# A vision tower on one core: the scan's state sums in four column groups of TensorE, its broadcast load in one DMA per pair of steps, and a layer norm whose roots are taken on a 128x74 tile

## The chip, the cores and the metric

The kernel runs on 1 core of a Trainium2 chip. It is written engine by engine: TensorE (PE), VectorE (DVE), ScalarE (ACT) and GpSimd (POOL) each have an instruction list with waits on semaphores, and SyncE (SP) issues nearly all DMAs. The metric is the device time of one execution in microseconds.

## The reference, cut to what matters

16 images become 37 tokens each (36 patches and a class token) of 192 features, 592 tokens in all. Five blocks follow each other, each needing the whole of the one before it: tokens, scan, mixture of experts 0, attention, mixture of experts 1. The scan block, where most of the change lies, computes

```
xz = x @ W_in;  xp, z = split(xz)                  # 384 channels each
Bm, Cm = split(xp @ W_x)                           # 64 states each
dt = softplus(xp @ W_dt + b_dt);  A = -exp(A_log)
for t in 37 tokens:                                # for each image, channel d, state n
    h = exp(dt[t, d] * A[n]) * h + dt[t, d] * x[t, d] * B[t, n]
    y[t, d] = sum over n of h[d, n] * C[t, n]
y = (y + xp * D) * silu(z);  out = y @ W_out
```

A layer norm, (x - mean) / sqrt(var + eps) over the 192 features of a token, stands at six places: at the end of the tokens block, at the head of the scan, of both mixtures and of the attention, and once more at the attention's end.

## The kernel before, in words

**Scan.** Features lie on partitions (96 at a time), tokens along the free dimension. For the recurrence the layout is another: partition u*64+n holds state n of channel half u (u = 0, 1), and one *step* n (there are `ALL` = 16 images x 8 steps = 128) treats 24 channels of each half over the 37 tokens, so 128x888 elements. A step passes through four engines:

- PE `spread` (L611) writes dt, kept as three bfloat16 parts in 12 rows, over the 64 state partitions of each half into one of three pairs of PSUM banks; it may be at most two scans ahead (L607).
- ACT (L687) takes exp(dt*A) in PSUM.
- POOL (L711) multiplies `xs`, dt*x repeated on the 64 state partitions of a half, by B, in place.
- DVE (L732) runs the recurrence as one scan instruction over the 888 elements, into `hs`, double-buffered by image.

`xs` has room for the 8 steps of one image, in four pairs j. dt*x is stored to `x_rows` in DRAM once, ahead of the loop, and read back by `load_x(b, j)` (L577 to L583): two DMAs, one for each half u, each of which reads 2*888 numbers of one DRAM row and writes them to 64 partitions. `load_x(b, j)` waits until both scans of pair j of the image before are done (L597). The 12 rows of dt go the same way through `bc_rows`: `store(b)` (L568), then `load(b)` (L574), two DMAs of 12 rows each. All of these are issued by SP, in the order written at L585 to L598: ahead of the loop two stores and all eight loads of x of image 0.

The sum over states is on PE, `sums` (L621): for each of the 37 tokens t one matmul of the 128x192 states of that token with a 128x74 window of `c_diag`, zero but for the columns t and 37+t, which hold C of the two halves; all 37 accumulate into one 74x192 tile. They are dealt out over the eight steps of the next image, 4 or 5 a step, the last five in step 0 of the image after it. ACT copies the sum out (`copy_y`, L679), PE transposes it (`turn_y`, L631), DVE adds it to `yT` (`take_y`, L723), POOL multiplies by silu(z) (`gate_y`, L702). After the loop, PE does the sums of image 15, then both halves of the output projection (`project_out`, L641), between which it turns image 15; DVE adds to `h` (L741).

**Layer norm.** `layer_norm_pe`, `_act`, `_dve` (L65 to L100) treat the tokens in two pieces of 296 (288 in the tokens block). A matmul with a 96x96 matrix of 1/192 gives the mean on every partition; DVE subtracts it (L91), ACT squares (L82), a second matmul gives the variance, again on all 96 partitions; ACT takes the root (L85), DVE the reciprocal (L96) and the product (L98), both on 96x296 a piece.

## Time and profile before

| | |
|---|---|
| three runs | 862.32, 866.6, 867.06 us; median 866.6 |
| the profiled execution, its own time | 861.81 us |
| its span, first to last instruction | 860.1 us |
| mean granted TensorE clock | 0.906 of full speed |
| busy, share of the span | PE 80%, DVE 60%, POOL 50%, ACT 39% |
| DMA | 85.74 MB, 100 GB/s over the span |

How to read it: the blocks are separated in time, each has its own limit, and a share over the whole span mixes them. PE and PEld are TensorE's matmuls and weight loads. A name with a q (SPq, PEq) is an engine's instruction queue: there, a wait or the issue of a DMA. A float32 matmul is two records in the trace. The DMA share is that of the core's 16 DMA engines; it can pass 1.00 a little in short stretches, as a transfer counts where it starts.

### The profile page before, as it was taken

The numbers are of one execution on the slowest core, as the hardware profiler recorded it, in microseconds if no ns is written. First come the engines' busy times: TensorE is split into PE (matmuls) and PEld (weight loads), VectorE is DVE, ScalarE is ACT, GpSimd is POOL, SyncE is SP. The second block draws the span as 40 slices with busy tenths as digits, with TensorE's granted clock in tenths as the row PEclk, the third lists the DMA queues.
The fourth block names the chain that finished last, engine by engine and source line by source line (L and its number), as shares of the span: only waits on it lengthen the run. The fifth ranks groups of instructions, "written<-read, shape, count | busy, mean of one in ns | idle before, by whom it ended". The sixth has DMA issues, their size and how long they took to land. (4 is left out here: it accounts for less than half of the span.)

```text
span 860.1 us, 11524 instructions
## 1 busy us (share of the span) xinstructions
PE 691.2 (80%) x4451; PEld 535.6 (62%) x4451; DVE 515.8 (60%) x594; ACT 334.4 (39%) x474; POOL 428.3 (50%) x308
## 2 busy tenths in 40 slices
PE   1849900699888998999993789999997887569997
PEld 1525600366555665666762679999984665349996
DVE  5065731988888998999816776553213565375542
ACT  1430331455444544455305433454402334346340
POOL 0030417687888888899717444455505011045541
PEclk9989955599999999999996789999996999869997
DMA  4040178999999999999407004230002000041200
GB/s 114 1 84 3 22 63 159 195 211 216 220 215 213 213 226 223 221 226 230 97 6 216 8 1 129 66 92 0 1 1 28 1 1 3 0 116 50 80 14 21
DMA packets 60466, 85.74 MB, mean 100 GB/s; under 512 B 35448, under 2 KB 49316, under 8 KB 60420
## 3 DMA queue, kind: packets, MB, share of 16 engines
q1 hardware_dynamic: 59344, 84.43, 45.7%
q10 hardware_dynamic: 1076, 0.68, 0.3%
q8 instruction: 31, 0.51, 0.3%
q14 instruction: 15, 0.12, 0.1%
HBM read 82.36 MB, written 2.73 MB: 99 GB/s over the span
## 5 line engine op out<-in xcount | busy, mean ns | idle before, releaser
L732 DVE TENSOR_TENSOR_SCAN hs<-PS,xs 128x888 f32<-128x888 f32 x128 | 248.6, 1992 | 60.8 <-ACT PS L687 32.4
L711 POOL TENSOR_TENSOR xs<-xs,bb 128x888 f32<-128x888 f32 x128 | 243.0, 1921 | 61.2 <-DMA xs<-x_rows 60.2
L621 PE MATMUL PS<-hs,c_diag 128*74 128x192 f32 x1184 | 224.7, 338 | 0.0
L621 PEld LDWEIGHTS PS<-hs,c_diag 128*74 128x74 f32 x1184 | 165.8, 148 | 42.5 <-issue 24.1
L687 ACT ACTIVATE PS<-PS,a_neg 128x864 f32<-128x864 f32 x128 | 123.5, 966 | 149.8 <-PE PS L611 148.5
L1201 POOL TENSOR_TENSOR moe_hid_lo<-moe_hid,moe_hid_hi 128x592 fp32r<-128x592 f32 x72 | 109.3, 1542 | 114.8 <-ACT moe_hid_hi L1373 114.6
L611 PE MATMUL PS<-rows_bc,sel 12*128 12x512 bf16 (+1 forms) x256 | 52.0, 378 | 65.3 <-DMA rows_bc<-bc_rows 36.8
L1246 PE MATMUL PS<-moe_x_hi,moe_w_hi 128*128 128x296 f32 x288 | 89.9, 322 | 16.1 <-issue 14.3
L1263 PE MATMUL PS<-moe_w_hi,moe_hid_hi 128*128 128x192 f32 (+1 forms) x360 | 97.5, 271 | 0.9 <-DVE moe_gT L1488 0.9
L1263 PE MATMUL PS<-moe_w_lo,moe_hid_hi 128*128 128x192 f32 (+1 forms) x360 | 97.4, 271 | 0.0
L1379 ACT ACTIVATE moe_hid<-PS,VB 128x592 f32<-128x592 f32 x72 | 54.3, 756 | 110.4 <-PE PS L1246 101.7
L1263 PE MATMUL PS<-moe_w_hi,moe_hid_lo 128*128 128x192 f32 (+1 forms) x360 | 97.2, 270 | 0.0
L1246 PE MATMUL PS<-moe_x_lo,moe_w_hi 128*128 128x296 f32 x288 | 86.8, 313 | 0.0
L1502 DVE SCALAR_TENSOR_TENSOR moe_acc<-PS,moe_gate,moe_acc 128x192 f32<-128x192 f32 (+1 forms) x70 | 26.4, 413 | 99.8 <-PE PS L1263 99.7
L611 PEld LDWEIGHTS PS<-rows_bc,sel 12*128 12x128 bf16 x256 | 12.5, 92 | 104.2 <-DVE hs L732 42.9
L1246 PEld LDWEIGHTS PS<-moe_x_hi,moe_w_hi 128*128 128x128 f32 x288 | 58.1, 202 | 18.2 <-issue 14.4
L1263 PEld LDWEIGHTS PS<-moe_w_hi,moe_hid_hi 128*128 128x128 f32 (+1 forms) x360 | 66.2, 184 | 1.3 <-DVE moe_gT L1488 1.2
L1263 PEld LDWEIGHTS PS<-moe_w_hi,moe_hid_lo 128*128 128x128 f32 (+1 forms) x360 | 66.1, 184 | 0.0
L1263 PEld LDWEIGHTS PS<-moe_w_lo,moe_hid_hi 128*128 128x128 f32 (+1 forms) x360 | 66.1, 184 | 0.0
L1246 PEld LDWEIGHTS PS<-moe_x_lo,moe_w_hi 128*128 128x128 f32 x288 | 58.0, 201 | 0.0
L1373 ACT CAST moe_hid_hi<-moe_hid 128x592 fp32r<-128x592 f32 x72 | 47.3, 679 | 0.0
L1246 PE MATMUL PS<-moe_x_hi,moe_w_lo 128*128 128x296 f32 x144 | 45.2, 314 | 0.0
(234 smaller groups left out, 823.1 us busy)
## 6 DMA issues: line engine op xcount, KB each, us to landing
xs<-x_rows SPq DMA_DIRECT2D x128, 444.0 KB, 9.7
moe_w<-in_L_ffn_w SPq DMA_DIRECT2D x8, 576.0 KB, 5.4
moe_w<-in_L_ffn_w SPq DMA_DIRECT2D x8, 384.0 KB, 3.4
moe_w<-in_L_ffn_w SPq DMA_DIRECT2D x16, 192.0 KB, 4.0
rows_bc<-bc_rows SPq DMA_DIRECT2D x32, 83.2 KB
moe_w<-in_L_ffn_W SPq DMA_DIRECT2D x8, 288.0 KB, 3.1
img<-in_x SPq DMA_DIRECT2D x3, 576.0 KB, 7.2
moe_w<-in_L_ffn_W SPq DMA_DIRECT2D x8, 192.0 KB, 2.5
```

The costliest lines, as they stand in the source:

```text
L611: mm = pe.matmul(decay_ps(n)[:, x0:x1], sel[r, c // (STEPS // 2), :], rows[r, b % 2, at + x0:at + x1], start=True, stop=True)
L621: mm = pe.matmul(bank(6 + b % 2)[0:2 * T, 0:DI // 2], c_diag[:, b % 2, 2 * T * t:2 * T * (t + 1)], hs[:, b % 2, :, t, :], start=(t == 0), ...
L687: act.activation(d, d, ACT.Exp, scale=a_neg[:, 0:1]).then_inc(s_da, 1)
L711: pool.tensor_tensor(x, x, bb[:, b % 2, :].unsqueeze(1).to_broadcast([128, GRP, T]), ALU.mult).then_inc(s_u, 1)
L732: dve.tensor_tensor_scan(hs[:, b % 2, :, :, c].rearrange("p f t -> p (f t)"), decay_ps(n), xs[:, c, :], 0.0, ALU.mult, ALU.add).then_inc(s ...
L1201: pool.tensor_tensor(hid_p[s][1][:, m, :], hid[(s * MC + m) % 3][:, :], hid_p[s][0][:, m, :].bitcast(F32), ALU.subtract).then_inc(s_hlo, 1)
L1246: mm = pe.matmul(bank(2 * ((s * MC + m) % 2) + p)[:, 0:b - a], w, x, start=(n == 0), stop=(n == 4))
L1263: mm = pe.matmul(bank(4 + j)[0:c, (i % 2) * D:(i % 2 + 1) * D], hid_p[s][hi][:, m, i * 128:i * 128 + c], w2_p[s][wi][:, m, :], start=(n == ...
L1373: act.copy(hid_p[s][0][:, m, :], hid[(s * MC + m) % 3][:, :]).then_inc(s_hhi, 1)
L1379: act.activation(hid[(s * MC + m) % 3][:, :].rearrange("p (i f) -> p i f", i=2), pair(2 * ((s * MC + m) % 2)), gelu, bias=VB[:, bass.ds(ro ...
L1502: a = dve.scalar_tensor_tensor(acc[0:c, i, :], o, gs, acc[0:c, i, :], ALU.mult, ALU.add)
```

## The change

- `load_x` is one DMA for both halves: it writes all 128 partitions, and its source counts 2 rows of DRAM (step: one half), each repeated 64 times, of 2*888 numbers. The wait on `s_x` goes from 32 to 16 an image.
- The order of SP's first issues: store 0, the first pair of x, store 1, then the first rows of dt, then the other three pairs of x.
- `sums`: the 37 tokens are dealt over four groups q of ten (the last of seven), token t = 10q + i. Each matmul has a 128x32 window of `c_diag` and writes partitions 32q to 32q+31 (columns i and 10+i of the window hold C of the two halves). Ten rounds i of four matmuls (three rounds of three) go into steps 1 to 4 of the next image, 3, 3, 2 and 2 rounds. `copy_y`, `turn_y`, `take_y` of an image move to steps 5, 5 and 6 of the next image, `copy_c` to step 2, `gate_y` to step 0 two images on. `take_y` is two instructions of 96x80.
- After the loop, the first half of the output projection comes ahead of the sums of image 15.
- Layer norm: the two pieces are interleaved over the tokens, in four blocks j of 74 (72) each; the variance is taken with 96x32 weights, block j on partitions 32j to 32j+31, so that a piece is a 128x74 tile; root and reciprocal run on that, and four matmuls with one row of ones each write the reciprocal on 96 partitions in PSUM, from where DVE multiplies. The scan's first projection waits for both pieces.

```diff
-def layer_norm_pe(pe, s, x, sq, over, mean_ps, var_ps, pieces):
-
-    for p, (a, b) in enumerate(pieces):
+def piece(x, width, p):
+
+    return x[:, :, 0:width].rearrange("p k (j q i) -> p k j q i", j=4, q=2)[:, :, :, p, :]
+
+
+def rstd_spread(s, width, p):
+
+    q = width // 8
+    return s["PS"][:, 4 * (1 - p) * BANK:4 * (2 - p) * BANK].rearrange("p (j f) -> p j f", j=4)[0:P, :, 0:q]
+
+
+def layer_norm_pe(pe, s, x, sq, over, width):
+    n, q = width // 2, width // 8
+    for p in range(2):
         for k in range(K):
-            mm = pe.matmul(mean_ps[p][0:P, 0:b - a], over, x[:, k, a:b], start=(k == 0), stop=(k == K - 1))
+            mm = pe.matmul(s["bank"](p)[0:P, 0:n], over, piece(x, width, p)[:, k], start=(k == 0), stop=(k == K - 1))
         mm.then_inc(s["mean"], 1)
-    for p, (a, b) in enumerate(pieces):
+    for p in range(2):
         pe.wait_ge(s["squared"], s["base"] + p + 1)
         for k in range(K):
-            mm = pe.matmul(var_ps[p][0:P, 0:b - a], over, sq[:, k, a:b], start=(k == 0), stop=(k == K - 1))
+            for j in range(4):
+                mm = pe.matmul(s["bank"](2 + p)[32 * j:32 * (j + 1), 0:q], over[:, 0:32], piece(sq, width, p)[:, k, j],
+                               start=(k == 0), stop=(k == K - 1))
         mm.then_inc(s["var"], 1)
-
-
-def layer_norm_act(act, s, xc, sq, std, eps, var_ps, pieces):
+    for p in range(2):
+        pe.wait_ge(s["rstd"], s["base"] + p + 1)
+        for j in range(4):
+            r = slice(32 * j, 32 * (j + 1))
+            mm = pe.matmul(rstd_spread(s, width, p)[:, j, :], s["first_row"][r, :], s["rstd_q"][r, p, 0:q],
+                           start=True, stop=True)
+        mm.then_inc(s["spread"], 1)
+
+
+def layer_norm_act(act, s, xc, sq, eps, width):
     act.activation(s["first"][:, :], eps[:, :], ACT.Sqrt)
-    for p, (a, b) in enumerate(pieces):
+    for p in range(2):
         act.wait_ge(s["centred"], s["base"] + p + 1)
-        act.activation(sq[:, :, a:b], xc[:, :, a:b], ACT.Square).then_inc(s["squared"], 1)
-    for p, (a, b) in enumerate(pieces):
+        act.activation(piece(sq, width, p), piece(xc, width, p), ACT.Square).then_inc(s["squared"], 1)
+    for p in range(2):
         act.wait_ge(s["var"], s["base"] + p + 1)
-        act.activation(std[:, a:b], var_ps[p][0:P, 0:b - a], ACT.Sqrt, bias=eps).then_inc(s["std"], 1)
-
-
-def layer_norm_dve(dve, s, x, xc, std, out, mean_ps, pieces):
-    for p, (a, b) in enumerate(pieces):
+        act.activation(s["rstd_q"][:, p, 0:width // 8], s["bank"](2 + p)[:, 0:width // 8], ACT.Sqrt,
+                       bias=eps[:, :]).then_inc(s["std"], 1)
+
+
+def layer_norm_dve(dve, s, x, xc, out, width):
+    n, q = width // 2, width // 8
+    for p in range(2):
         dve.wait_ge(s["mean"], s["base"] + p + 1)
-        dve.tensor_tensor(xc[:, :, a:b], x[:, :, a:b],
-                          mean_ps[p][0:P, 0:b - a].unsqueeze(1).to_broadcast([P, K, b - a]),
+        mean = s["bank"](p)[0:P, 0:n].rearrange("p (j i) -> p j i", j=4)
+        dve.tensor_tensor(piece(xc, width, p), piece(x, width, p), mean.unsqueeze(1).to_broadcast([P, K, 4, q]),
                           ALU.subtract).then_inc(s["centred"], 1)
-    for p, (a, b) in enumerate(pieces):
+    for p in range(2):
         dve.wait_ge(s["std"], s["base"] + p + 1)
-        dve.reciprocal(std[:, a:b], std[:, a:b]).then_inc(s["rstd"], 1)
-        dve.wait_ge(s["rstd"], s["base"] + p + 1)
-        dve.tensor_tensor(out[:, :, a:b], xc[:, :, a:b],
-                          std[:, a:b].unsqueeze(1).to_broadcast([P, K, b - a]),
+        dve.reciprocal(s["rstd_q"][:, p, 0:q], s["rstd_q"][:, p, 0:q]).then_inc(s["rstd"], 1)
+    for p in range(2):
+        dve.wait_ge(s["spread"], s["base"] + p + 1)
+        dve.tensor_tensor(piece(out, width, p), piece(xc, width, p),
+                          rstd_spread(s, width, p).unsqueeze(1).to_broadcast([P, K, 4, q]),
                           ALU.mult).then_inc(s["out"], 1)
...
-        std = sb("std", [P, TOK])
-        norm = dict(layer_norm_sems(sem), first=sb("first_sqrt", [P, 1]))
+        first_row = sb("first_row", [128, P])
+        norm = dict(layer_norm_sems(sem), first=sb("first_sqrt", [128, 1]), rstd_q=sb("rstd_q", [128, 2, TOK // 8]),
+                    first_row=first_row, PS=PS, bank=bank)
 
...
+                pool.memset(first_row[:, :], 0.0).then_inc(s_const, 1)
+                pool.wait_ge(s_const, 5)
+                for j in range(4):
+                    pool.memset(first_row[32 * j:32 * j + 1, :], 1.0).then_inc(s_const, 1)
+                pool.wait_ge(s_const, 9)
...
+    CG, CT = 4, 10
+    TP = CG * CT
+    TILES = CT * 33
...
-        Cs = sb("Cs", [128, TOK])
-
-        c_diag = sb("c_diag", [128, 2, T * (2 * T + 1) + T])
+        Cs = sb("Cs", [128, TOK + TP - T])
+
+        c_diag = sb("c_diag", [128, 2, CG * TILES])
...
-                    pe.wait_ge(L["std"], L["base"] + 2)
+                    pe.wait_ge(L["out"], L["base"] + 2)
                     for p, (a, b) in enumerate(HALVES):
-                        pe.wait_ge(L["out"], L["base"] + p + 1)
...
-                    for u in range(2):
-                        src = x_d[b, 2 * u:2 * u + 2].rearrange("m p t -> (m p t)")[at:at + 2 * COLS]
-                        sp.dma_start(xs[u * NS:(u + 1) * NS, 2 * j:2 * j + 2, :].rearrange("p s f -> p (s f)"),
-                                     src.partition_broadcast(NS)).then_inc(s_x[j], 16)
+                    src = x_d[b].rearrange("(u m) p t -> u (m p t)", u=2)[:, at:at + 2 * COLS]
+                    sp.dma_start(xs[:, 2 * j:2 * j + 2, :].rearrange("p s f -> p (s f)"),
+                                 src.unsqueeze(1).to_broadcast([2, NS, 2 * COLS])).then_inc(s_x[j], 16)
 
                 store(0)
+                load_x(0, 0)
                 store(1)
-                for j in range(STEPS // 2):
-                    load_x(0, j)
                 for b in range(B):
                     sp.wait_ge(s_wr[b % 2], 16 * (b // 2 + 1))
                     from_one(sp, s_pdt, STEPS * (b - 1))
                     load(b)
+                    if b == 0:
+                        for j in range(1, STEPS // 2):
+                            load_x(0, j)
                     if b + 2 < B:
                         store(b + 2)
...
-                    for t in range(first, last):
-                        mm = pe.matmul(bank(6 + b % 2)[0:2 * T, 0:DI // 2],
-                                       c_diag[:, b % 2, 2 * T * t:2 * T * (t + 1)], hs[:, b % 2, :, t, :],
-                                       start=(t == 0), stop=(t == T - 1))
-                    if last == T:
+                    for i in range(first, last):
+                        for q in range(CG):
+                            t = q * CT + i
+                            if t < T:
+                                at = q * TILES + 32 * i
+                                mm = pe.matmul(bank(6 + b % 2)[32 * q:32 * q + 32, 0:DI // 2],
+                                               c_diag[:, b % 2, at:at + 32], hs[:, b % 2, :, t, :],
+                                               start=(i == 0), stop=(i == CT - 1 or t == T - 1))
+                    if last == CT:
                         mm.then_inc(s_y, 1)
 
...
-                        mm = pe.transpose(bank(6 + b % 2)[0:P, 256 + c * 2 * T:256 + (c + 1) * 2 * T],
-                                          y_tok[:, b % 2, c * P:(c + 1) * P], ident[0:2 * T, 0:2 * T])
+                        mm = pe.transpose(bank(6 + b % 2)[0:P, 256 + c * 128:256 + (c + 1) * 128],
+                                          y_tok[:, b % 2, c * P:(c + 1) * P], ident[:, :])
...
-                    if c == 0 and b >= 2:
-                        sums(b - 2, share[STEPS - 1], T)
-                    if c == 2 and b >= 2:
-                        turn_y(b - 2)
-                    if c >= 1 and b >= 1:
-                        sums(b - 1, share[c - 1], share[c])
-                sums(B - 2, share[STEPS - 1], T)
-                turn_y(B - 2)
-                sums(B - 1, 0, T)
+                    if b >= 1 and 1 <= c < len(ROUNDS):
+                        sums(b - 1, ROUNDS[c - 1], ROUNDS[c])
+                    if b >= 1 and c == 5:
+                        turn_y(b - 1)
                 pe.wait_ge(s_wout, 16)
-                project_out(0, B // 2)
+                pe.wait_ge(s_sc, ALL - 2)
+                project_out(0, B // 2, 2 * ((ALL - 3) % 3))
+                sums(B - 1, 0, CT)
                 turn_y(B - 1)
-                project_out(1, B)
+                project_out(1, B, 2 * ((ALL - 2) % 3))
 
             @block.scalar
...
-                        diag = c_diag[u * NS:(u + 1) * NS, b % 2, u * T:u * T + T * (2 * T + 1)]
-                        act.copy(diag.rearrange("p (t x) -> p t x", x=2 * T + 1)[:, :, 0],
-                                 Cs[u * NS:(u + 1) * NS, b * T:(b + 1) * T]).then_inc(s_cb, 1)
+                        diag = c_diag[u * NS:(u + 1) * NS, b % 2, :].rearrange("p (t x) -> p t x", x=33)
+                        act.copy(diag[:, :, u * CT],
+                                 Cs[u * NS:(u + 1) * NS, b * T:b * T + TP]).then_inc(s_cb, 1)
...
-                    if c == 1 and b >= 2:
-                        copy_y(b - 2)
-                    if c == 4:
+                    if c == 5 and b >= 1:
+                        copy_y(b - 1)
+                    if c == 2:
                         copy_c(b)
                         if b + 1 < B:
                             copy_b(b + 1)
-                copy_y(B - 2)
                 copy_y(B - 1)
 
...
-                    if c == STEPS - 1 and b >= 2:
+                    if c == 0 and b >= 2:
                         gate_y(b - 2)
...
-                    o = yT[:, :, b * T:(b + 1) * T].rearrange("p (u c) t -> p u c t", u=2)
-                    dve.tensor_tensor(o, bank(6 + b % 2)[0:P, 256:256 + 4 * T].rearrange("p (c u t) -> p u c t", c=2, u=2),
-                                      o, ALU.add).then_inc(s_yd, 1)
+                    for u in range(2):
+                        o = yT[:, 2 * u:2 * u + 2, b * T:b * T + TP].rearrange("p c (q i) -> p c q i", i=CT)
+                        y = bank(6 + b % 2)[0:P, 256:512].rearrange("p (c q x) -> p c q x", c=2, q=CG)
+                        add = dve.tensor_tensor(o, y[:, :, :, u * CT:(u + 1) * CT], o, ALU.add)
+                    add.then_inc(s_yd, 1)
 
...
-                    if c == 4 and b >= 2:
-                        take_y(b - 2)
-                take_y(B - 2)
+                    if c == 6 and b >= 1:
+                        take_y(b - 1)
+
+                def add_out(p, first_bank):
+                    dve.wait_ge(s_po, p + 1)
+                    a, b = HALVES[p]
+                    dve.tensor_tensor(h[:, :, a:b], h[:, :, a:b], halves(bank(first_bank, 2))[0:P, :, 0:b - a], ALU.add)
+
+                add_out(0, 2 * ((ALL - 3) % 3))
                 take_y(B - 1)
-                for p, (a, b) in enumerate(HALVES):
-                    dve.wait_ge(s_po, p + 1)
-                    for m in range(K):
-                        dve.tensor_tensor(h[:, m, a:b], h[:, m, a:b], bank(2 * m + p)[0:P, 0:b - a], ALU.add)
+                add_out(1, 2 * ((ALL - 2) % 3))
 
```

## Rows read from the trace of the kernel before

**Rows 1.** Busy time by stretch; header above, then clock and DMA.

```profile
core 0: us, PE busy (x) PEld busy (x) DVE busy (x) ACT busy (x) POOL busy (x), PEclk, DMA share, GB/s
...
120.00:147.00 27.00, 1.45 (x6) 0.38 (x6) 0.04 (x1) 2.54 (x4) 14.01 (x8) 0.50 0.91 160
147.00:427.00 280.00, 251.00 (x1391) 168.96 (x1392) 250.19 (x142) 137.99 (x189) 235.44 (x135) 0.94 0.98 208
```

**Rows 2.** Costliest groups of the page, part 5, of the scan.

```profile
L732 DVE TENSOR_TENSOR_SCAN hs<-PS,xs 128x888 f32<-128x888 f32 x128 | 248.6, 1992 | 60.8 <-ACT PS L687 32.4
L711 POOL TENSOR_TENSOR xs<-xs,bb 128x888 f32<-128x888 f32 x128 | 243.0, 1921 | 61.2 <-DMA xs<-x_rows 60.2
L621 PE MATMUL PS<-hs,c_diag 128*74 128x192 f32 x1184 | 224.7, 338 | 0.0
```

**Rows 3.** Waits, whole span: who for whom, us, times, longest.

```profile
POOL xs L711 <- DMA xs<-x_rows: 60.2, 46, 18.2
...
PE PS L611 <- DMA rows_bc<-bc_rows: 36.8, 1, 36.8
...
DVE hs L732 <- POOL xs L711: 17.8, 14, 2.6
```

**Rows 4.** DMA issues of the page, part 6: KB each, median us to landing.

```profile
xs<-x_rows SPq DMA_DIRECT2D x128, 444.0 KB, 9.7
...
rows_bc<-bc_rows SPq DMA_DIRECT2D x32, 83.2 KB
```

**Rows 5.** Stretches of DMA, columns as in the first group.

```profile
122.00:123.00 1.00, 0.00 (x0) 0.00 (x0) 0.00 (x0) 0.00 (x0) 0.00 (x0) 0.50 0.98 100
463.00:464.00 1.00, 1.00 (x6) 1.00 (x7) 0.00 (x0) 1.00 (x2) 0.87 (x1) 0.50 0.91 344
300.00:350.00 50.00, 44.98 (x250) 30.57 (x250) 44.15 (x25) 24.28 (x34) 44.25 (x26) 0.97 1.03 224
12.30:13.20 0.90, 0.86 (x5) 0.68 (x5) 0.90 (x4) 0.00 (x0) 0.00 (x0) 1.00 0.14 46
```

**Rows 6.** Order of time, 4 to 8 us: ScalarE's queue issues DMAs.

```profile
4.53 0.28 ACTq L213 DMA_DIRECT2D rows<-in_L_tok_pos_embedding  x1
...
6.32 1.44 ACTq L224 DMA_DIRECT2D wl<-in_L_tok_W_lin  x3
```

**Rows 7.** Order of time, 120 to 147 us: the scan's start.

```profile
120.44 0.95 SPq L568 DMA_DIRECT2D bc_rows<-parts  x2
...
121.43 7.13 SPq L582 DMA_DIRECT2D xs<-x_rows  x8
128.61 0.96 SPq L574 DMA_DIRECT2D rows_bc<-bc_rows  x2
...
146.96 2.01 DVE L732 TENSOR_TENSOR_SCAN hs<-PS,xs 128x888 f32<-128x888 f32 x1 [31.73 <-ACT PS L687]
```

**Rows 8.** Order of time on PE, 424 to 450 us: after the last scan.

```profile
426.93 12.19 PE L621 MATMUL PS<-hs,c_diag 128*74 128x192 f32 x74
...
444.22 4.23 PE L641 MATMUL PS<-yT,w_out 96*96 96x296 f32 x16 [0.98 <-POOL yT L702]
```

**Rows 9.** Order of time on DVE, the same stretch.

```profile
422.42 3.88 DVE L732 TENSOR_TENSOR_SCAN hs<-PS,xs 128x888 f32<-128x888 f32 x2
...
448.49 0.83 DVE L741 TENSOR_TENSOR h<-h,PS 96x296 f32<-96x296 f32 x2 [4.16 <-PE PS L641]
```

**Rows 10.** Order of time on DVE, 740 to 752 us: a layer norm.

```profile
743.80 2.00 DVE L96 RECIPROCAL std<-std 96x296 f32<-96x296 f32 x1 [1.60 <-ACT std L85]
...
748.55 0.77 DVE L98 TENSOR_TENSOR y_att<-xc,std 96x592 f32<-96x592 f32 x1
750.27 1.54 DVE L1003 TENSOR_TENSOR h<-h,y_att 96x592 f32<-96x592 f32 x2 [0.95 <-ACT y_att L954]
```

**Rows 11.** Groups by shape: times, busy us, mean ns, idle before.

```profile
L96 DVE RECIPROCAL std<-std 96x296 f32<-96x296 f32 x10 | 20.0, 1995 | 6.7 <-ACT std L85 6.7
...
L886 PE MATMUL PS<-pT,v_att 37*32 37x37 f32 x384 | 6.0, 199 | 4.9 <-ACT pT L931 4.9
```

More of the change, by code:

```diff
@@ L280, in _ @@
                 pe.wait_ge(s_y0, 4)
-                layer_norm_pe(pe, L, y0, sq, over[:, :], [bank(0), bank(1)], [bank(2), bank(3)], pieces)
+                layer_norm_pe(pe, L, y0, sq, over[:, :], NP)
             @block.vector
@@ L319, in build_scan_block @@
     pair = g["pair"]
[L320 removed]
+    xn, xc, sq = (g[n] for n in ("xn", "xc", "sq"))
     GRP = P // 4
@@ L471, in _ @@
                     act.wait_ge(s_pj, 10)
-                    act.copy(halves(Cs[:, :]), pair(2)).then_inc(s_eva, 1)
+                    act.copy(halves(Cs[:, 0:TOK]), pair(2)).then_inc(s_eva, 1)
                     def first_parts(m):
@@ L553, in build_scan_block @@
         ALL = B * STEPS
-        share = [T * s // STEPS for s in range(STEPS + 1)]
+        ROUNDS = (0, 3, 6, 8, CT)
         def decay_ps(n):
```

60 lines of the change are left out of this document (30 added, 30 removed).

## The prediction

> **What bounds the kernel now.** I read first the busy time by stretch: the blocks follow each other, and the scan's loop, 147 to 427 us, is a third of the span. In it PE is busy 251 of 280 us, DVE 250, POOL 235, and the DMA share is 0.98 [rows 1]. So four things run near their limit at once and I need the price of a step on each. DVE: 128 scans of 1.99 us, 255 us; POOL: 128 products of 1.92 us [rows 2]. PE: 37 sums an image; the 74 records after the last scan take 12.19 us, 0.33 us a matmul [rows 8], 12.2 us an image of about 17.5. DMA: 128 loads of x, 444.0 KB each, 58.2 MB in all [rows 4], move at 224 GB/s with the engines full [rows 5]: 260 us. The loop lasts from 146.96 [rows 7] to the end of the last scan, 422.42 + 3.88 = 426.3 us [rows 9], 279 us: 24 us above DVE's own work, spread over small waits of DVE for POOL and of POOL for x [rows 3]. Ahead of it nothing scans until 147: the first rows of dt are issued at 128.61, behind eight loads of x, and PE waits 36.8 us for them [rows 3, 7].
>
> But does it use all? Look at 12.3 to 13.2 us: the share stands at 0.14 with 46 GB/s [rows 5]. Two engines of 16 would give 0.125. What is in flight then is the end of the three loads of `wl`, 128 rows each, queued behind a dozen small loads of `rows`, most of 2 or 4 rows, and one of 74 (2 times 37) [rows 6]. Had those been dealt evenly, all 16 queues would end together. Two end 0.9 us late, which is what the small transfers put ahead of them: a transfer with two rows, or twice 37, goes to the same two engines. The new load of x writes 128 rows, but its source counts 2 rows outermost, each 64 times; it can be cut in 16 only if the cut goes by the destination. No transfer of before has a count of 2 on one side and 128 on the other, so the trace leaves that open; a cut must be one that both sides can make, and on the source's side I see only two pieces. I forecast two engines.
>
> The Trainium skill (DMA: Bandwidth & Descriptors, Why a DMA increments its semaphore by 16 and not by 1) says the engine count is the largest up to 16 that divides the slowest count above one of both sides, here 2; its Rules for kernel authors warn of a leading broadcast dimension. By that rule the time would be the 1740 us below, by a cut along the destination the 812 of the first rival; the stretch at 0.14 agrees with the rule as far as two rows go.
>
> **The change part by part, on two engines.**
> - *x loads.* 64 of 0.91 MB. Two engines move 46 GB/s [rows 5]; two at the weight loads' speed, 47. These packets are 7.1 KB against the 0.8 KB of `wl`, so the fixed part of each weighs less: I take 50, an estimate. 58.2 MB / 50 GB/s = 1164 us. Bounds: 46 GB/s gives 1265; 54 (an estimate for the larger packets, as far above 50 as 46 is below) 1078; the speed of an engine in the x loads themselves, 13.6 each if it was the repeated source and not the partitions, 2140 us.
> - *dt rows.* They share those queues: a load is 12 rows of 6.9 KB, twice, so two rows an engine, 0.6 us; a store is 5.2 KB an engine at 100/(16*0.98) = 6.4 GB/s [rows 5], 0.8 us. 16 * 1.4 = 22 us.
> - *Depth.* Load j of an image may go when both scans of j are done; three pairs are still queued by then, over 50 us of transfers, so the queues never run dry and latency costs nothing.
> - *Start and end of the loop.* The first x load follows one store and not two, and the tokens block ends 2.5 us earlier (below): first bytes at about 120 us. After the last landing: two products and a scan, 2*1.92 + 1.99 = 5.8 us [rows 2]. The last scan ends at 120 + 1164 + 22 + 6 = 1312, against 426.3: +886 us.
> - *State sums.* Ten rounds for 37 matmuls. That matmuls in different column groups overlap, rows show: the attention's 192 of 37 columns take 6.0 us, 31 ns each [rows 11], where 0.33 us for 192 columns [rows 8] scales to 64. A round is taken at one matmul, 0.33 us, 3.3 us an image. Inside the loop that is worth nothing, PE being idle for most of 73 us an image. Its moved `copy_y`, `turn_y`, `take_y`, `gate_y` and the second `take_y` likewise lie under the DMA wait.
> - *After the last scan.* Before: sums until 439.1, copy, turn, add and gate until 444.2, projection 4.2, add 0.9 [rows 8, 9]: 23.0 us to 449.3. Now one projection half is done earlier. PE will be near its lower clock, 0.50 as in the idle stretch before the loop [rows 1], so rounds 6.6, chain 5.1, projection 8.4, add 0.9: 21. -2 us.
> - *Layer norms.* Two reciprocals of 2.0 us stand in series, 743.80 to 748.5 [rows 10]; on 74 columns each is 0.5, an estimate by columns. Saved: 3.0, and 0.2 on each root; added: a matmul hop to PE and back, about 0.7 for the last piece. 2.5 us a norm. Bounds: 0.5 (the hop costs 1 us on each, the interleaved views slow DVE by a fifth) and 3.5. It counts at four places (tokens, attention twice, mixture 1): at the scan the projection waits for weights anyway, at mixture 0 ScalarE is still casting weights. One lies ahead of the loop: 3 * 2.5 = -7.5 us here.
> - *First rows ahead of x.* Worth 14 us on 16 engines, nothing here: the first image is bound by x.
>
> Sum: 860.1 + 886 - 2 - 7.5 = 1737 us of span; the profiled run took 1.7 us more than its span, 861.8, which is 0.6% under the median 866.6, inside the runs' own spread. Forecast **1740 us**; its own range, 1640 to 1850, comes from 54 and 46 GB/s.
>
> **The rivals.**
> - *All 16 engines take part (the other side).* If the cut goes by the 128 destination rows, a pair takes 0.91/344 = 2.6 us, 10.6 of about 16.5 us an image, and x stops binding. Then DVE binds: 128 * 1.99 + 16 * 0.5 = 263 against 279, -16. First scan: only one pair (2.6 us) and not four (3.6 MB at 224, 16 us) lies ahead of the rows, -14. Tail at full clock: 3.3 + 5.1 + 4.2 + 0.9 = 13.5 against 23.0, -9.5. Norms -10. 861.8 - 49.5 = **812 us**, 800 to 845. For it: the weight loads' speed to 128 partitions, and nothing in the trace that forbids it. It decides from 9 engines on: 9 * 25 = 225 GB/s is what x gets now.
> - *Two engines at the x loads' own speed.* 27 GB/s: 2140 + 22 us of transfers, 1740 + 976 = **2720 us**. Against it: two-engine traffic shows 46.
> - *16 engines, but column groups do not overlap.* Then steps 1 and 2 hold twelve matmuls in series, 4.0 + 0.4 us each, steps 3 and 4 2.7 and 2.4: an image 21.9 us, 350 for 263, and 9 more in the tail: **910 us**. Against it: the 31 ns.
> - *Gains cancel*, within 0.5% of now: would need 9 or so engines.
>
> **How the numbers follow.** Two engines at about 23 to 27 GB/s: 0.55; two (or few) slower still: 0.07; 16 engines with the gains: 0.32; 16 without overlap: 0.03; no change: 0.03. Faster by over 0.5% 0.32, the same 0.03, slower 0.65; 0.5% is about what a measurement of this kernel tells from nothing. To hold 8 in 10 the range must span both signs: 806 to 1850.
>
> **What would show it.** On the profile after: DMA share about 0.13 to 0.2 through the loop at 46 to 54 GB/s, x landing after 50 us or more, POOL waiting on x for over 900 us, scans evenly in pairs 18 us apart; then the first part is right. If the share is 0.6 at 210 GB/s with DVE over 95% busy, the destination sets the cut, and I was wrong there. Right or wrong apart from that: 37 sums in 3.3 us at full clock after the last scan, reciprocals of 0.5 us, no wait of PE for dt rows beyond some 15 us.

## The result, and the profile after

| | |
|---|---|
| before, 4 runs beside it | 865.89 us median (862.32 to 867.06) |
| after, 4 runs | **1688.14 us** median (1685.04 to 1690.78) |
| after / before | 1.9505, 95% interval 1.9447 to 1.9563 |
| after, the profiled execution | 1689.56 us, span 1687.6 us, mean granted clock 0.622 |

The time nearly doubles, 3% below the 1740 us forecast. Every ratio here leaves out executions more than 1.5% above the fastest of their kernel, so it can differ a little from the quotient of the medians. The page's strips of 40 slices (DMA share in tenths, GB/s) and its rows for the scan and its products, of after:

```profile
span 1687.6 us, 11961 instructions
...
DMA  2241111111111111111111111111104031010220
GB/s 58 45 32 56 54 57 53 56 53 57 57 53 57 53 57 57 52 56 53 56 56 53 57 53 57 54 54 56 53 41 117 1 99 47 1 15 2 60 66 18
...
L767 DVE TENSOR_TENSOR_SCAN hs<-PS,xs 128x888 f32<-128x888 f32 x128 | 252.9, 1999 | 894.3 <-POOL xs L744 863.2
L744 POOL TENSOR_TENSOR xs<-xs,bb 128x888 f32<-128x888 f32 x128 | 242.7, 1913 | 901.0 <-DMA xs<-x_rows 901.0
```

POOL waits 901.0 us for x, for 60.2 before [rows 3], and DVE 863.2 us for POOL; both work as long as before in the sum. 901.0 - 60.2 = 841 us of new waiting stand against 827.5 us of longer span. The strip shows why no engine is busy: 26 of the 40 slices, the loop's, stand at 0.1 of the DMA engines and 52 to 57 GB/s, where the share over the loop before is 0.98 [rows 1]. By stretch of after (start to end, busy time of PE, PEld, DVE, ACT and POOL, granted clock, DMA share, GB/s): the scan's start, the loop, its end and one steady stretch.

```profile
118.00:144.00 26.00, 1.46 (x6) 0.39 (x6) 0.00 (x0) 2.46 (x4) 3.31 (x2) 0.50 0.20 53
144.00:1263.00 1119.00, 195.40 (x1406) 67.61 (x1406) 255.80 (x159) 139.28 (x190) 245.35 (x142) 0.51 0.14 55
1263.00:1283.00 20.00, 14.32 (x155) 8.82 (x156) 5.93 (x11) 4.04 (x7) 4.06 (x22) 0.92 0.28 76
300.00:400.00 100.00, 16.20 (x112) 5.32 (x112) 23.84 (x14) 12.21 (x16) 23.16 (x13) 0.50 0.15 56
```

A share of 0.14 is 2.2 of 16 engines, the reading of 12.3 to 13.2 us in [rows 5], now for 1100 us on end. Against [rows 1] the loop is 1119 us and not 280 for the same 250 us of DVE. SP's order of time at the scan's start, of after (start, duration, queue):

```profile
119.02 0.62 SPq L613 DMA_DIRECT2D xs<-x_rows  x1
...
122.84 14.09 SPq L606 DMA_DIRECT2D rows_bc<-bc_rows  x2
136.97 17.68 SPq L613 DMA_DIRECT2D xs<-x_rows  x3
...
159.71 30.93 SPq L606 DMA_DIRECT2D rows_bc<-bc_rows  x1
```

And POOL's from there:

```profile
140.69 3.78 POOL L744 TENSOR_TENSOR xs<-xs,bb 128x888 f32<-128x888 f32 x2 [29.30 <-DMA xs<-x_rows]
159.44 3.79 POOL L744 TENSOR_TENSOR xs<-xs,bb 128x888 f32<-128x888 f32 x2 [14.96 <-DMA xs<-x_rows]
176.72 3.79 POOL L744 TENSOR_TENSOR xs<-xs,bb 128x888 f32<-128x888 f32 x2 [13.49 <-DMA xs<-x_rows]
```

POOL starts a pair of steps as the pair's load has landed, so its starts are the landings: 140.69 the first, 1256.84 the last, 63 gaps of 17.72 us on average, the shortest regular one 16.98 us. A pair is 909,312 bytes (888.0 KB): 53.6 GB/s in the short gaps, 26.8 an engine if two carry it. The gaps follow much the same pattern in each image, 17.2, 18.5, 17.0 and 18.5 us in the third. The scans come in pairs at that pitch.

### The profile page after: what moved, and what is told of

The parts are those of the page before. It is cut to its first block and busy times, and to the rows that moved or that the text cites. A ratio compares the mean times of both kernels' runs of the same rounds, so it can differ in the third digit from the quotient of the medians.

```text
span 1687.6 us, 11961 instructions
## 1 busy us (share of the span) xinstructions
PE 632.6 (37%) x4691; PEld 432.9 (26%) x4691; DVE 503.3 (30%) x610; ACT 333.3 (20%) x474; POOL 424.2 (25%) x313
## 5 line engine op out<-in xcount | busy, mean ns | idle before, releaser
L767 DVE TENSOR_TENSOR_SCAN hs<-PS,xs 128x888 f32<-128x888 f32 x128 | 252.9, 1999 | 894.3 <-POOL xs L744 863.2
L744 POOL TENSOR_TENSOR xs<-xs,bb 128x888 f32<-128x888 f32 x128 | 242.7, 1913 | 901.0 <-DMA xs<-x_rows 901.0
L644 PE MATMUL PS<-rows_bc,sel 12*128 12x512 bf16 (+1 forms) x256 | 76.8, 547 | 945.5 <-DVE hs L767 712.2
L644 PEld LDWEIGHTS PS<-rows_bc,sel 12*128 12x128 bf16 x256 | 13.2, 99 | 1015.2 <-DVE hs L767 772.5
L658 PE MATMUL PS<-hs,c_diag 128*32 128x192 f32 x1184 | 113.8, 519 | 9.8 <-DVE hs L767 9.8
L1301 PE MATMUL PS<-moe_w_hi,moe_hid_hi 128*128 128x192 f32 (+1 forms) x360 | 101.5, 282 | 0.9 <-DVE moe_gT L1526 0.9
L1301 PE MATMUL PS<-moe_w_lo,moe_hid_hi 128*128 128x192 f32 (+1 forms) x360 | 101.3, 281 | 0.0
L1301 PE MATMUL PS<-moe_w_hi,moe_hid_lo 128*128 128x192 f32 (+1 forms) x360 | 101.1, 281 | 0.0
L1301 PEld LDWEIGHTS PS<-moe_w_hi,moe_hid_hi 128*128 128x128 f32 (+1 forms) x360 | 69.8, 194 | 1.3 <-DVE moe_gT L1526 1.2
L1301 PEld LDWEIGHTS PS<-moe_w_hi,moe_hid_lo 128*128 128x128 f32 (+1 forms) x360 | 70.0, 194 | 0.0
L1301 PEld LDWEIGHTS PS<-moe_w_lo,moe_hid_hi 128*128 128x128 f32 (+1 forms) x360 | 69.9, 194 | 0.0
L658 PEld LDWEIGHTS PS<-hs,c_diag 128*32 128x32 f32 x1184 | 50.1, 161 | 60.2 <-issue 26.0
## 6 DMA issues: line engine op xcount, KB each, us to landing
xs<-x_rows SPq DMA_DIRECT2D x64, 888.0 KB
```

The source lines that it names most:

```text
L644: mm = pe.matmul(decay_ps(n)[:, x0:x1], sel[r, c // (STEPS // 2), :], rows[r, b % 2, at + x0:at + x1], start=True, stop=True)
L658: mm = pe.matmul(bank(6 + b % 2)[32 * q:32 * q + 32, 0:DI // 2], c_diag[:, b % 2, at:at + 32], hs[:, b % 2, :, t, :], start=(i == 0), stop ...
L744: pool.tensor_tensor(x, x, bb[:, b % 2, :].unsqueeze(1).to_broadcast([128, GRP, T]), ALU.mult).then_inc(s_u, 1)
L767: dve.tensor_tensor_scan(hs[:, b % 2, :, :, c].rearrange("p f t -> p (f t)"), decay_ps(n), xs[:, c, :], 0.0, ALU.mult, ALU.add).then_inc(s ...
L1301: mm = pe.matmul(bank(4 + j)[0:c, (i % 2) * D:(i % 2 + 1) * D], hid_p[s][hi][:, m, i * 128:i * 128 + c], w2_p[s][wi][:, m, :], start=(n == ...
```

## The experiments

Each ratio is to the kernel before, run on the same chip between its rounds; the times in brackets below are the medians of all those runs of before. Runs 1 to 4 shared one chip and its runs of before (860.0 us), 5 to 8 another (862.36), 9 to 12 a third (861.66). Only within such a four are small differences read.

**1. One DMA or two** (`e1_two_dmas`): the kernel after, with x loaded as before.

```diff
-                    src = x_d[b].rearrange("(u m) p t -> u (m p t)", u=2)[:, at:at + 2 * COLS]
-                    sp.dma_start(xs[:, 2 * j:2 * j + 2, :].rearrange("p s f -> p (s f)"),
-                                 src.unsqueeze(1).to_broadcast([2, NS, 2 * COLS])).then_inc(s_x[j], 16)
+                    for u in range(2):
+                        src = x_d[b, 2 * u:2 * u + 2].rearrange("m p t -> (m p t)")[at:at + 2 * COLS]
+                        sp.dma_start(xs[u * NS:(u + 1) * NS, 2 * j:2 * j + 2, :].rearrange("p s f -> p (s f)"),
+                                     src.partition_broadcast(NS)).then_inc(s_x[j], 16)
...
```

> The changed kernel with the load of x of before: two DMAs of 64 partitions a pair, all else as changed. If the single DMA on two engines is the whole loss, x is back at 224 GB/s; the loop is then bound by it, 58.2 MB in 260 us and the dt rows, 268 to 275 us, and what the other parts gain shows: first scan some 14 us earlier, the tail 9.5 us shorter, norms 8 to 10 us: 828 us, 820 to 845. Rival, that the loss lies in another part (the sums in column groups, the moved steps, the order of issues): it stays above 1500.

Measured: 834.53 us (829.9 to 837.08), ratio 0.9744 (0.9656 to 0.9833). Against the 1688 us of after, the whole loss is in the one DMA; the rest of the change makes the kernel 2.6% faster. The stretch 150 to 350 us stands again at a full DMA share:

```profile
150.00:350.00 200.00, 130.75 (x1074) 47.29 (x1074) 184.12 (x116) 101.19 (x138) 182.45 (x106) 0.59 1.04 231
```

PE is busy 131 of 200 us where the kernel before has 177 in that stretch, and DVE 184 for 177: PE has been relieved, x still binds at 231 GB/s, and POOL waits 42.1 us for it.

**2. The one DMA alone** (`e2_one_dma_alone`): the kernel before with the reverse of that edit and nothing else of the change.

> The kernel before with the single DMA alone. Two engines: 64 pairs of 17.3 us and 22 us of dt rows, so 1120 us of loop as in the changed kernel; without its shorter tail and norms 15 to 20 us above its 1688: 1705 us, 1695 to 1720. Rival, that the loss needs the other parts too: near 866.

Measured: 1713.64 us (1711.15 to 1715.63), ratio 1.9982 (1.9805 to 2.0158).

```profile
150.00:350.00 200.00, 55.14 (x190) 31.47 (x190) 45.42 (x25) 26.08 (x35) 42.09 (x23) 0.55 0.15 54
```

The same 54 GB/s at 0.15. Runs 1 and 2 undo and do the same edit from both ends: 835 to 1688 and 860 to 1714, 854 us each time.

**3. Four engines** (`e3_four_engines`). If the count that the source has outermost (2) is the number of engines, a count of 4 must double the speed, with the same bytes into the same partitions. dt*x is stored twice, and the source counts 4 rows, each repeated 32 times.

```diff
-    x_d = nc.dram_tensor("x_rows", [B, KI, P, T], F32).ap()
+    COPIES = 2
+    x_d = nc.dram_tensor("x_rows", [B, 2, COPIES, KI // 2, P, T], F32).ap()
...
-                    src = x_d[b].rearrange("(u m) p t -> u (m p t)", u=2)[:, at:at + 2 * COLS]
+                    src = x_d[b].rearrange("u r m p t -> (u r) (m p t)")[:, at:at + 2 * COLS]
                     sp.dma_start(xs[:, 2 * j:2 * j + 2, :].rearrange("p s f -> p (s f)"),
-                                 src.unsqueeze(1).to_broadcast([2, NS, 2 * COLS])).then_inc(s_x[j], 16)
+                                 src.unsqueeze(1).to_broadcast([2 * COPIES, NS // COPIES, 2 * COLS])).then_inc(s_x[j], 16)
...
```

> The changed kernel, with x_rows stored twice in DRAM, so that the same single DMA counts 4 source rows outermost, each 32 times; size, packets, destination and queue are the same. If the outer count of the source sets the number of engines, a pair takes half, 8.6 us instead of 17.3: 64 * 8.6 = 553 us less, 5 to 15 us more for the four added stores: 1145 us, 1120 to 1170, DMA share in the loop near 0.27. Rival, that reading one repeated DRAM row is what is slow: a pair takes 17 us still, 1690 us.

Measured: 1168.25 us (1162.19 to 1171.16), ratio 1.3639 (1.3511 to 1.3766).

```profile
150.00:350.00 200.00, 61.91 (x456) 20.74 (x456) 83.66 (x50) 48.85 (x67) 79.06 (x45) 0.52 0.29 104
```

Share 0.29 for 0.15 and 104 GB/s for 54: twice the engines, each as fast as before (26 GB/s). The first load of x goes out at 132.2 us instead of 119.0, which the four further stores cost. That the 128 partitions of the destination, the packet size or the one semaphore set the speed is excluded: they are as in after. The rows are now 4, each read 32 times and not 64; that reading one row over and over is what is slow is excluded only by run 4, which reads each of 2 rows 64 times as after does.

**4. All engines** (`e4_halves_interleaved`). The two halves u are placed on alternate partitions, 2n + u instead of 64u + n. Then the source counts the 64 repetitions outermost and the two rows inside, and the whole is still one DMA a pair. The weights of B and C are loaded once and not twice, and doubled column by column on GpSimd, and the window of C is masked with `half_of` (1 on the partitions of one half).

```diff
                     src = x_d[b].rearrange("(u m) p t -> u (m p t)", u=2)[:, at:at + 2 * COLS]
                     sp.dma_start(xs[:, 2 * j:2 * j + 2, :].rearrange("p s f -> p (s f)"),
-                                 src.unsqueeze(1).to_broadcast([2, NS, 2 * COLS])).then_inc(s_x[j], 16)
+                                 src.unsqueeze(0).to_broadcast([NS, 2, 2 * COLS])).then_inc(s_x[j], 16)
...
-                        diag = c_diag[u * NS:(u + 1) * NS, b % 2, :].rearrange("p (t x) -> p t x", x=33)
-                        act.copy(diag[:, :, u * CT],
-                                 Cs[u * NS:(u + 1) * NS, b * T:b * T + TP]).then_inc(s_cb, 1)
+                        diag = c_diag[:, b % 2, :].rearrange("p (t x) -> p t x", x=33)
+                        act.activation(diag[:, :, u * CT], Cs[:, b * T:b * T + TP], ACT.Identity,
+                                       scale=half_of[:, u:u + 1]).then_inc(s_cb, 1)
...
```

> The changed kernel with another layout of the state partitions: partition 2n+u in place of 64u+n. The same single DMA then counts 64 outermost (step 0) and the 2 rows inside, and writes the same 128 partitions. If the outer count sets the engines, all 16 take part and a pair takes 2.6 to 2.8 us; DVE binds the loop, 262 to 268 us; 812 us as the first rival of the prediction had it, 800 to 830. Rival, that any single load of two rows over 128 partitions is slow: 1690 us. Added work is small: B and C weights doubled on GpSimd ahead of the loop, and C copied over 128 partitions with a scale of 0 or 1 instead of over 64.

Measured: **798.31 us** (794.51 to 802.48), ratio **0.9328** (0.9232 to 0.9425). It beats both kernels. Its stretch 150 to 350 us:

```profile
150.00:350.00 200.00, 132.94 (x1193) 50.31 (x1194) 200.00 (x130) 111.39 (x155) 200.00 (x117) 0.65 0.88 253
```

And in order of time its first scans, eight scans of its loop, its last scan, and PE's two projection halves with the last sums between them:

```profile
126.83 3.91 DVE L774 TENSOR_TENSOR_SCAN hs<-PS,xs 128x888 f32<-128x888 f32 x2 [14.54 <-ACT PS L728]
...
186.56 15.28 DVE L774 TENSOR_TENSOR_SCAN hs<-PS,xs 128x888 f32<-128x888 f32 x8
...
370.31 5.89 PE L685 MATMUL PS<-yT,w_out 96*96 96x296 f32 x16 [0.73 <-issue]
...
372.31 1.99 DVE L774 TENSOR_TENSOR_SCAN hs<-PS,xs 128x888 f32<-128x888 f32 x1
...
376.13 3.45 PE L665 MATMUL PS<-hs,c_diag 128*32 128x192 f32 x74
...
381.77 4.23 PE L685 MATMUL PS<-yT,w_out 96*96 96x296 f32 x16 [1.03 <-POOL yT L742]
```

DVE and POOL are busy 200.00 of 200 us, and the DMA engines have slack for the first time (0.88). This is the prediction's first rival, carried out in another way: the loop is bound by DVE, which waits for nobody after its first scan. POOL is as full, 248.5 us from its first product at 123.1 to the end of its last, so by these rows a faster DVE alone would gain next to nothing, which was not tried. The first scan begins at 126.83 for 146.96 before [rows 7], the loop lasts 247.5 us for 279.3, and from the last scan to the last add it is 12.5 us for 23.0 [rows 8, 9]: 20.1 + 31.8 + 10.5 = 62 us of the 67.7 between the two spans. The loop is shorter than the rival's 263 us because eight scans in a row take 15.28 us, 1.91 each, although one is recorded at 1.98: their records overlap by 0.07 us. [Rows 9] had it already, two scans in 3.88. The first projection half, moved ahead of the sums, is not quite free here: it ends 1.8 us after the last scan, and the sums wait for it.

**5. The same matmuls, group by group** (`e5_group_by_group`). Run 4 with the two loops over tokens exchanged: all matmuls of a step into one column group, then those of the next. Same count, same shapes.

```diff
-                    for i in range(first, last):
-                        for q in range(CG):
+                    for q in range(CG):
+                        for i in range(first, last):
...
```

> The interleaved kernel (e4) with the same 37 matmuls of a sum in another order: all rounds of column group 0, then of group 1, and so on, so that neighbours share a group. If the gain of the sums comes from neighbours in different groups running together, it goes: a step of twelve takes 3 to 4 us and not 1.1 to 2.1, PE sets the pace in four of eight steps, some 4 us an image, and the sums after the last scan go from 3.45 us to 11 or 12: 872 us, 840 to 900. Rival, that 32 columns of weights in place of 74 are what made them fast, or that TensorE finds the overlap itself: 798 us, 3.5 us after the last scan.

Measured: 830.12 us (826.55 to 834.2), ratio 0.9673 (0.9564 to 0.9781). After the last scan:

```profile
398.15 10.35 PE L665 MATMUL PS<-hs,c_diag 128*32 128x192 f32 x74
```

37 matmuls in 10.35 us, 0.280 each at granted clock 1.00, where run 4 has them in 3.45, 0.093 each, also at 1.00. So it is the alternation over column groups that overlaps them, three deep; the narrower window alone takes 0.33 us [rows 8] to 0.28. The loss was expected at some 74 us and is 32: in the loop the first two steps of an image take 4.07 and 2.58 us of sums for 2.15 and 2.06 (at 259 and 251 us of the two traces), and PE catches a part by running ahead of DVE (how much was not measured). Between the two traces the loop grows by 22.0 us to 269.5 and the tail by 10.1. DVE waits 32.5 us for ACT, which stands behind PE, where run 4 has 14.5. The direction stands, my price for it was twice too high.

**6 and 11. The old layer norm** (`e6_old_norm`, `e11_old_norm_again`). Run 4 with reciprocal and root on 96x296 as before.

```diff
-        act.activation(s["rstd_q"][:, p, 0:width // 8], s["bank"](2 + p)[:, 0:width // 8], ACT.Sqrt,
-                       bias=eps[:, :]).then_inc(s["std"], 1)
+        act.activation(s["std_tile"][:, a:b], s["bank"](2 + p)[0:P, 0:n], ACT.Sqrt, bias=eps[0:P, :]).then_inc(s["std"], 1)
...
-        dve.reciprocal(s["rstd_q"][:, p, 0:q], s["rstd_q"][:, p, 0:q])
+        dve.reciprocal(std[:, a:b], std[:, a:b])
...
```

> e4 with the layer norm of before in all six places. By the attention's last norm, 8.9 us before and 5.6 in the changed kernel, one is worth 3.3 us; four count if the scan's and mixture 0's are hidden behind weights, 13 us: 811 us. If all six count 818; if the forecast's 2.5 us was right 808.

> Interleaved, with the layer norm of before. If a norm is worth 3.3 us on the path at four places, 811 us, 13 above the base of the same chip; if the clock of the mixtures differs by chance between runs and made the earlier gap, 3 to 5 above it.

Measured: 811.34 us, ratio 0.945 (0.9349 to 0.9552); then, beside a base on the same chip, 810.08 us (808.27 to 810.69), ratio 0.9474 (0.9426 to 0.9522).

Not all of this is the price of the old norm in the kernel before. Runs 6 and 11 keep the new rule that the scan's first projection waits for both pieces. From the first subtraction of that norm to the first projection it is 9.6 us in run 11 (58.41 to 67.97), 6.5 in run 10, and 7.4 in the kernel before, where the projection starts with the first piece done and its last wait is for the weights.

**7 and 12. The old order of the first issues** (`e7_old_order`, `e12_old_order_again`). Run 4 with both stores and all x of image 0 ahead of the first rows of dt.

```diff
                 store(0)
-                load_x(0, 0)
                 store(1)
+                for j in range(STEPS // 2):
+                    load_x(0, j)
...
```

> e4 with SP's order of before: two stores and all four pairs of x of image 0, then the first rows of dt. The rows then land behind 3.6 MB of x instead of 0.9 MB. At the 250 to 340 GB/s that x now has, 8 to 11 us later, and the first scan with them: 807 us. Rival, that the order is worth nothing since three of the four pairs must land soon anyway: 798 us.

> Interleaved, with the order of the first issues of before. By the first scan of its earlier trace (8.5 us later) 806 us, 8 above the base; if the pairs of x that are in early give it back in the first image, 0 to 2 above it.

Measured: 806.67 us, ratio 0.938 (0.9287 to 0.9472); then 810.38 us (804.74 to 811.9), ratio 0.9466 (0.9406 to 0.9526). The first scan begins at 135.36 us (run 7) and 135.93 (run 12), for 126.83 (run 4) and 125.47 (run 10). From SP's first store, which opens the stage, it is 20.6 and 21.9 us for 11.5 and 11.3.

**10. The base of the last four** (`e10_interleaved_again`): run 4 unchanged.

> The fastest kernel so far once more, on the chip on which its two variants and the kernel before run: 798 us, ratio 0.93 +- 0.01. It is the base against which the next two are read.

Measured: 799.94 us (792.25 to 802.69), ratio 0.9353 (0.9285 to 0.9421). By medians of this chip the norm is worth 10.1 us and the order 10.4, but the ratios' intervals (base up to 0.9421, norm from 0.9426, order from 0.9406) part for the norm by next to nothing and for the order not at all. Run against run it is clear: six runs of the base lie at 792.25 to 802.69 us, six of the old norm at 808.27 to 810.69, six of the old order at 804.74 to 811.9, without overlap. The traces say where: 8.5 to 10.5 us at the first scan for the order, 3.3 to 3.4 us a norm (below).

**8. Two queues** (`e8_two_queues`). Is x slow in two DMAs of 64 partitions because the second stands behind the first in one queue? Run 1, with the loads of half 1 issued by ScalarE.

```diff
+                    if n >= 4 and n % 2 == 0 and (n - 4) // 2 < (B - 1) * STEPS // 2:
+                        at_b, at_j = divmod((n - 4) // 2, STEPS // 2)
+                        act.wait_ge(s_sc, STEPS * at_b + 2 * at_j + 2)
+                        load_half(act, at_b + 1, at_j, 1)
```

> e1 (two DMAs of 64 partitions a pair) with the second half's DMA issued from ScalarE's queue instead of SP's, right after the exp by which its buffer is known to be free. Two theories of what holds x at 224 to 240 GB/s. If two transfers to the two halves run one behind the other whichever queue they come from, nothing changes but ScalarE's time to issue: 834 us or a little more. If all engines share half the memory side only while one half's transfer is in flight, then two queues that each engine serves in turn reach both halves at once, x goes at 300 GB/s or more, and the loop falls to DVE's own time: 800 to 812 us.

Measured: 831.89 us (828.14 to 836.41), ratio 0.9699 (0.9587 to 0.9812), the same as run 1 within both intervals.

```profile
150.00:350.00 200.00, 121.88 (x1088) 45.67 (x1080) 184.06 (x117) 103.38 (x141) 181.61 (x105) 0.65 1.03 230
```

230 GB/s at 1.03 for 231 at 1.04: who issues the halves doesn't matter. The two halves of a pair go out close together (at 202.48 and 203.17 us for one pair) and take 8.5 us to land in the median, so they are under way together. The edit moves one thing more: all four first loads of half 1 go out ahead of the rows of dt, and the first scan begins 3.2 us later than in run 1.

**9. The full-width load alone** (`e9_before_interleaved`). The kernel before with only the placement and the load of run 4 (and so the weights of B and C loaded once): sums, order and norm as before.

> The kernel before with the interleaved placement of the two halves and one DMA a pair that all engines share; sums, order of the first issues and layer norm as before. If x held the loop of before, it now goes to the next limit, DVE's 128 scans at the 1.91 us pitch seen in back-to-back scans (245 us) or PE's 251 us of busy time, say 255 for 279 us; the eight x loads ahead of the first rows of dt take about 13 us and not 16, so the first scan comes some 8 to 10 us earlier (weights are loaded once, not twice, too). Together 825 to 832 us, ratio 0.96. If instead PE's 37 serial matmuls an image held the loop, it stays at 275 to 280 us, and only the earlier start is left: 848 to 853 us, ratio 0.985.

Measured: 836.67 us (832.5 to 842.36), ratio 0.98 (0.9728 to 0.9871), between the two expectations.

```profile
150.00:200.00 50.00, 47.80 (x263) 32.18 (x264) 46.60 (x28) 25.53 (x36) 45.13 (x26) 0.94 0.82 236
200.00:250.00 50.00, 49.00 (x284) 33.37 (x283) 47.63 (x28) 26.34 (x37) 47.58 (x29) 1.00 0.86 243
```

DMA falls from full to 0.82 to 0.86, and PE stands at 49 of 50 us at full clock: with x out of the way PE's serial sums bind, and the loop lasts 260.5 us (136.79 to 397.25), for 279.3 before and 247.5 in run 4. So x was the first limit of the kernel before and PE the next, 13 us above DVE. The wide load alone gives 2.0%, the rest alone (run 1) 2.6%, both 6.5 to 6.7%. That together they give more than their sum is little beyond these intervals; the loops show it more firmly: 19 us shorter in run 9, 4 in run 1 (275.1 us), 32 in run 4.

## Why the prediction came out right

Its own terms, on the profiled execution: the last scan was to end at 1312 us and ended at 1263.05 (49 early), the tail was to take 21 us and took 12.2 (9 short), the rest 403.3 us and took 412.3 (9 long). 1737 - 49 - 9 + 9 = 1688, the span. Two of the three errors cancel, which is luck. The signs that were named came: share 0.14, 901 us of waits of POOL, pairs of scans 17.7 us apart.

- **Two engines: right**, and shown by share and speed in after and run 2, and by runs 3 and 4 as a rule in the leading count. The Trainium skill (DMA: Bandwidth & Descriptors, Why a DMA increments its semaphore by 16 and not by 1), which takes the largest number up to 16 that divides the leading count on both sides, gives 2, 4 and 16 for runs 2, 3 and 4. Their shares agree: 0.15 and 0.29, and run 4's 0.88, which fewer than 14 engines can't give. The wide cut along the destination, the condition of the first rival, was wrong for this source.
- **The size of x: the mis-sized term.** 50 GB/s was taken, 53.6 measured. 64 pairs of 16.98 us are 1087 us for the 1164 of the sum. The bound of 54 was the right value; that the packets' size is what brings it, as I had argued, no run shows. *dt rows* went the other way: (17.72 - 16.98) * 63 = 47 us over the loop for 22. That this excess is theirs is read from where it stands: an image's fourth gap, with a load and a store of dt rows in it, is 18.4 us as a rule, and 17.85 in the two images whose gap has no store; the second gap is 17.8 to 18.9 from the second image on, and 17.28 in the last, behind which no load of dt rows follows. No run removes them. Together 1134 for 1186, and 49 of these 52 us are the early end.
- **Depth: right.** POOL's waits are all for x; the queues did not run dry (share 0.14 throughout).
- **First rows ahead of x: right that it buys nothing there**, 144.03 for 146.96 us, but not for the reason given. Only one pair is ahead of the rows; on two engines they still wait behind it, PE 35.7 us for them in after and 36.8 before [rows 3]. The sign that was named last, no wait beyond 15 us, missed by that; in all PE waits 16 times for rows of dt in after, 233.3 us, and from the second image on it costs nothing, as DVE waits for POOL and POOL for x. With all engines (run 7 to run 4) it is 8.5 us, and run 12 to run 10 10.5. The rival's 14 also held the faster load of x, and for both together it was right: from SP's first store to the first scan it is 26.5 us before [rows 7] and 11.5 in run 4.
- **Column groups overlap: right** (run 5), and right that it is worth nothing under the DMA wait. The rival that they would not, 910 us, was priced from 12 serial matmuls a step with nothing to catch them; run 5 shows 830.
- **The tail: 12.2 us and not 21.** Order of time in after:

```profile
1245.87 7.48 PE L678 MATMUL PS<-yT,w_out 96*96 96x296 f32 x16 [1.34 <-issue]
...
1261.06 1.99 DVE L767 TENSOR_TENSOR_SCAN hs<-PS,xs 128x888 f32<-128x888 f32 x1
...
1263.10 4.93 PE L658 MATMUL PS<-hs,c_diag 128*32 128x192 f32 x74 [9.75 <-DVE hs L767]
...
1270.23 4.23 PE L678 MATMUL PS<-yT,w_out 96*96 96x296 f32 x16 [1.03 <-POOL yT L735]
```

  The forecast was rounds 6.6, chain 5.1, projection 8.4, add 0.9; measured are 4.93, 2.2, 4.23 and 0.77. Two steps failed. I held TensorE at its lower level for all of it. The first projection half did run near there (7.48 us, at granted 0.50, that is 1.2 GHz, up to 1250 us and at 0.69 on average from there to 1254), but it lies before the last scan, where nothing waits. The sums ran at 0.50 for their first 2 us and at 0.81 on average over the next 3, and the second half had 1.00: 4.23 us, as before [rows 8]. And the chain of 5.1 us, read between sums and projection of before, held the first projection half, which this change moves out. It stands there in the trace of before, and in run 9 too, from 409.97 on:

```profile
438.96 4.15 PE L641 MATMUL PS<-yT,w_out 96*96 96x296 f32 x16
```

- **Layer norms: right in kind; for one norm the gain was taken a quarter too small, for the sum too large.** From the first subtraction to the end of the last product the attention's last norm takes 8.9 us before (740.44 to 749.32, [rows 10]) and 5.6 after, the tokens' 3.4 us less as well; 2.5 was taken. The reciprocal is 0.62 us on 74 columns for the 0.5 by columns. The start of that norm in before, then its rows in after:

```profile
740.44 0.77 DVE L91 TENSOR_TENSOR xc<-y_att,PS 96x592 f32<-96x592 f32 x1 [16.44 <-PE PS L69]
```

```profile
1572.90 0.77 DVE L114 TENSOR_TENSOR xc<-y_att,PS 96x592 f32<-96x592 f32 x1 [16.93 <-PE PS L80]
...
1575.63 1.31 DVE L118 RECIPROCAL rstd_q<-rstd_q 128x74 f32<-128x74 f32 x2 [0.97 <-ACT rstd_q L105]
1576.86 1.59 DVE L121 TENSOR_TENSOR y_att<-xc,PS 96x592 f32<-96x592 f32 x2
```

  At the scan nothing is gained, as forecast: the first projection follows the first subtraction by 7.4 us before and 7.7 after, both times released by the weights, `w_c` last.

- **The rest of the span: a term that I did not have.** The norms should have saved 7.5 us behind the scan, yet the rest took 1.5 us more. Over the first mixture's middle the granted clock is 0.90 in after (1326 to 1426 us) and 0.98 in before (500 to 600). It is no effect of the change: run 4 has 0.98 over the same work, and run 10, the same kernel as run 4, 0.91; from the scan's last add to the end run 10 takes 412.1 us and run 4 405.6. Of the 14 traces three show 0.98 there (before, runs 3 and 4) and eleven 0.88 to 0.91. Among these eleven the rest takes 416.1 us on average with the old norm (runs 2, 6, 9, 11) and 411.0 with the new: some 5 us for the three norms and not 7.5. In the pair before and after it is hidden, because the trace of before has the higher clock. One pair of traces can't tell such small terms.
- **The rivals.** The first, 812 us, describes run 4 at 798: loop 263 for 247.5, tail 13.5 for 12.5, and the first scan 14 us earlier for 15.0, counted from SP's first store (20.1 in all; that store is issued 5.1 us earlier, mostly by the tokens' norm). Ten of the 15.5 us in the loop are the scan's pitch of 1.91 us, for which I took the record's 1.99. Its place in the chances was fair as a mechanism, but this load could not reach it.

What stays open: why an engine moves 26 to 27 GB/s of x when two or four are at work, but 253 / (16 * 0.88) = 18 when all 16 are (run 4) and 231 / (16 * 1.04) = 14 when a transfer goes to 64 partitions (run 1). Run 8 only excludes the queue. That a pair of engines shares something on the side of 64 partitions was argued from [rows 5] and was not tried by itself.

## What to carry to other kernels

Before one DMA replaces several, write down the outermost count above one on both sides: in a broadcast load it must not be the small number of distinct rows. Place the copies so that the repetition stands outermost and the rows alternate inside it, even at the price of another partition layout. A DMA share far under 1 while an engine waits for DMA is the sign to look for, and share times 16 tells roughly how many engines carry it (2.2 for 2 in after, 4.6 for 4 in run 3, all transfers of the stretch counted). Where two limits lie within a few per cent, as x and PE here, lifting either alone shows little, and pairs of matmuls into different column groups must alternate in program order to overlap.

## What the runs showed of the hardware that was not expected

- **SyncE is held while it issues, when few engines drain the queue.** In after the two loads of dt rows at 122.84 us took 14.09 us to issue, the next three of x 17.68, and one load of dt rows at 159.71 us 30.93. In run 4 the longest issue of x is 1.1 us. It is a matter of degree: at the scan's start a load of dt rows takes up to 4.1 us to issue in run 4 and 8.4 in the kernel before. Whatever SP issues next stands behind it.
- **Back-to-back scans overlap by 0.07 us**: recorded 1.98 to 1.99 us, pitch 1.91 (run 4), which over 128 is 9 us.
- **Overlap over four column groups is three deep and not four**: 0.280 us a matmul in one group, 0.093 in alternation.
- **A slower granted clock can cost nothing.** In run 4 PE stands at 0.65 through the loop, between its levels of 1.2 and 2.4 GHz, for 0.93 before in the same stretch; DVE waits for nobody after its first scan. After the last scan it would cost: there the sums of after at 0.50 to 0.81 take 4.93 us and those of run 4 at 1.00 3.45.
